# Layer normalisation of a hidden tile moved from VectorE to ScalarE in a graph network's first MLP

## The edit

VectorE no longer computes (h - mean) * rstd on the 128x512 tile. It computes shift = -mean * rstd, one number per row, at the head of iteration g for tile g-2. ScalarE then computes h * rstd + shift in place, with scale and bias per row. ScalarE does this for tile g+1 ahead of the GELU of tile g. VectorE additionally waits, before it overwrites a mean or a shift in its three-deep buffer, until ScalarE has normalised the tile that used it.

```diff
--- before.py
+++ after.py
@@ -169,6 +169,7 @@
     bcol = take(2)
     hmv = take(6).rearrange("p (b s) -> p b s", b=3)
     hrstd = take(4)
+    hshift = take(4)
     mean_var = take(TILES * 2)[:, :].rearrange("p (t s) -> p t s", t=TILES)
     rstd = take(TILES + 1)[:, 0:TILES]
     shift = take(TILES + 1)[:, 0:TILES]
@@ -351,6 +352,7 @@
     s_hve = sem("hidden_variance_plus_eps_ready")
     s_hrs = sem("hidden_rstd_ready")
     s_hn = sem("hidden_normalised")
+    s_hsh = sem("hidden_shift_ready")
     s_hnT = sem("hidden_transposed")
     s_gel = sem("gelu_ready")
     s_o = sem("mlp_product_ready")
@@ -739,7 +741,17 @@
         act.wait_ge(s_w, 16 * 6)
         act.wait_ge(s_ast[0], 16 * 2)
         act.wait_ge(s_ast[1], 16 * 2)
+        def normalise(g):
+
+            n = g % 3
+            act.wait_ge(s_hsh, g + 1)
+            act.activation(hid[n], hid[n], ACT.Identity, bias=hshift[:, n:n + 1], scale=hrstd[:, n:n + 1])\
+                .then_inc(s_hn, 1)
+
+        normalise(0)
         for g in range(TILES):
+            if g + 1 < TILES:
+                normalise(g + 1)
             gelu(g)
             if g == DEG_GELU:
                 act.wait_ge(s_dgr, 1)
@@ -1380,6 +1392,13 @@
 
         dve.wait_ge(s_w, 16 * 5)
         for g in range(TILES + 4):
+            if 2 <= g < TILES + 2:
+                n = (g - 2) % 3
+                dve.wait_ge(s_hrs, g - 1)
+                if g >= 5:
+                    dve.wait_ge(s_hn, g - 4)
+                dve.scalar_tensor_tensor(out=hshift[:, n:n + 1], in0=hmv[:, n, 0:1], scalar=-1.0,
+                                         in1=hrstd[:, n:n + 1], op0=ALU.mult, op1=ALU.mult).then_inc(s_hsh, 1)
             if g < TILES:
                 b = g % 3
                 if g >= 3:
@@ -1401,12 +1420,10 @@
             if g < TILES:
                 dve.wait_ge(s_hb, g + 1)
                 dve.bn_stats(hstat, hid[b]).then_inc(s_hbn, 1)
-            if 2 <= g < TILES + 2:
-                n = (g - 2) % 3
-                dve.wait_ge(s_hrs, g - 1)
-                dve.tensor_scalar(hid[n], hid[n], hmv[:, n, 0:1], hrstd[:, n:n + 1], ALU.subtract, ALU.mult)                    .then_inc(s_hn, 1)
             if g < TILES:
                 dve.wait_ge(s_hbn, g + 1)
+                if g >= 3:
+                    dve.wait_ge(s_hn, g - 2)
                 dve.bn_aggr(hmv[:, b, :], hstat).then_inc(s_hmv, 1)
                 dve.wait_ge(s_hmv, g + 1)
                 dve.tensor_scalar(hrstd[:, b:b + 1], hmv[:, b, 1:2], LN_EPS, None, ALU.add).then_inc(s_hve, 1)
```

## What the kernel has to compute

```python
agg = jax.ops.segment_sum(x[src], dst, num_segments=N_NODES)
h = (1.0 + eps) * x + agg
h = h @ W1 + b1                                   # 3125 x 512
mu = jnp.mean(h, axis=-1, keepdims=True)
var = jnp.var(h, axis=-1, keepdims=True)
h = (h - mu) * jax.lax.rsqrt(var + LN_EPS) * ln_g + ln_b
h = jax.nn.gelu(h, approximate=False)
return h @ W2 + b2
```

## Baseline

| what | before |
|---|---|
| device time, median of 3 runs | 1425.71 us (1425.18 to 1426.45) |
| the profiled execution's own time | 1425.04 us |
| its span in the profile | 1423.2 us |
| TensorE (PE) busy | 1256.9 us, 88% |
| VectorE (DVE) busy | 962.0 us, 68% |
| ScalarE (ACT) busy | 519.5 us, 36% |
| mean granted clock of TensorE | 0.941 of full |
| first MLP, W1 product of tile 0 to the next aggregation | about 304 to 416 us of the span |

### Profiler output for the unedited kernel

The page is one execution under the profiler, slowest core; times in us unless marked ns, Lnnn a source line. Parts: engine busy times, 40 slices in busy tenths (PEclk is TensorE's granted clock), DMA queues, the critical chain, the costliest instruction groups (busy, mean ns, idle before and its releaser), DMA issues.

```text
span 1423.2 us, 20568 instructions
## 1 busy us (share of the span) xinstructions
PE 1256.9 (88%) x5884; PEld 718.2 (50%) x5884; DVE 962.0 (68%) x3035; ACT 519.5 (36%) x935; POOL 64.7 (5%) x72
## 2 busy tenths in 40 slices
PE   3777687799869999995999999989999999749997
PEld 1223233355457777773555555445555544437775
DVE  8999888876752333434888888858888888742332
ACT  7566676643450010003533333444333334430100
POOL 3000000001320000002000000000000000020000
PEclk9978878899979999996999999999999999979999
DMA  6000000047610000107133333330333330960011
GB/s 181 1 1 1 10 1 10 10 142 297 276 28 0 0 1 22 25 0 160 26 81 67 79 81 81 81 81 17 74 73 81 81 87 2 404 237 0 0 37 36
DMA packets 194883, 102.30 MB, mean 72 GB/s; under 512 B 161671, under 2 KB 186478, under 8 KB 194798
## 3 DMA queue, kind: packets, MB, share of 16 engines
q1 hardware_dynamic: 194798, 101.36, 25.0%
HBM read 30.44 MB, written 26.67 MB: 40 GB/s over the span
## 4 chain that ended last, share of the span: by engine, by line
PE 73%; DVE 17%; issue 4%; DVEq 3%; ACT 2%; DMA 0%; SPq 0%; POOL 0%; ACTq 0%
PE psum L907 24%; PE psum L1058 19%; PE psum L1068 19%; DVE adjacency L1288 6%; DVE arena L1261 4%; PE psum L988 2%; PE psum L949 2%; PE psum L854 2%; PE psum L872 2%; DVEq L1288 1%; DVEq L1277 1%; PE psum L1039 1%; PE psum L937 1%; DVE arena L1256 1%; PE psum L926 1%
## 5 line engine op out<-in xcount | busy, mean ns | idle before, releaser
L907 PE MATMUL psum<-adjacency,arena 128*128 (+1 forms) x2500 | 349.5, 301 | 26.2 <-issue 17.3
L1058 PE MATMUL psum<-arena 128*128 (+1 forms) x700 | 307.1, 541 | 1.5 <-ACT arena L780 1.5
L907 PEld LDWEIGHTS psum<-adjacency,arena 128*128 128x128 f16 x2500 | 244.0, 98 | 125.8 <-issue 24.7
L1068 PE MATMUL psum<-adjacency,arena 128*128 128x448 f32 x700 | 300.1, 538 | 3.4 <-DVE adjacency L1590 3.4
L1590 DVE CUSTOM_DVE_ANT_0 adjacency<-adjacency 128x448 f32<-128x448 f32 x350 | 213.9, 623 | 19.6 <-PE psum L1058 9.1
L1583 DVE CUSTOM_DVE_ANT_0 adjacency<-adjacency,psum 128x448 f32<-128x448 f16 x350 | 215.0, 617 | 9.4 <-PE psum L1058 5.7
L872 PE MATMUL psum<-arena 125*128 125x500 f16 x400 | 159.6, 462 | 67.0 <-DVE arena L1261 64.8
L795 ACT ACTIVATE adjacency<-adjacency,arena 128x448 f32<-128x448 f32 x350 | 197.3, 655 | 44.4 <-DVE arena L1607 44.4
L1068 PEld LDWEIGHTS psum<-adjacency,arena 128*128 128x128 f32 x700 | 132.3, 189 | 133.6 <-issue 112.5
L673 ACT ACTIVATE arena<-psum 128x500 f16<-128x500 f32 x276 | 158.9, 588 | 93.1 <-PE psum L872 53.4
L1058 PEld LDWEIGHTS psum<-arena 128*128 128x128 f32 x700 | 129.0, 189 | 123.0 <-issue 107.9
(11 more groups left out here) (181 smaller groups left out, 819.9 us busy)
## 6 DMA issues: line engine op xcount, KB each, us to landing
adjacency_by_src<-adjacency SPq DMA_DIRECT2D x5, 4000.0 KB, 23.1
adjacency<-adjacency_by_src SPq DMA_DIRECT2D x2, 8800.0 KB, 25.5
adjacency<-adjacency SPq DMA_DIRECT2D x1, 4000.0 KB, 17.5
x_after_l<-arena SPq DMA_DIRECT2D x10, 320.0 KB, 11.2
arena<-x_after_l SPq DMA_DIRECT2D x10, 320.0 KB, 3.5
arena<-in_x SPq DMA_DIRECT2D x8, 320.0 KB, 4.2
adjacency<-adjacency_by_src SPq DMA_DIRECT2D x1, 2400.0 KB, 10.2
early_aggregates<-arena SPq DMA_DIRECT2D x4, 320.0 KB, 2.4
```

What stands on the lines that cost most here:

```text
L907: last = pe.matmul(psum[:, bank, 0:HALF], parts_of(p)[:, tt // BT, k, tt % BT, :], A[:, tt, ds(c * BW + h * HALF, HALF)], start=start, sto ...
L1058: pe.matmul(psum[:, j % SBANKS, 0:SW], HT[:, j * P:(j + 1) * P], HT[:, ds(c * SW, SW)], start=True, stop=True).then_inc(s_s, 1)
L1068: pe.matmul(psum[:, 5 + b, 0:SW], H[:, j, :], Z[b][:, j, :], start=(j == 0), stop=(j == TILES - 1))\
```

## A guess before measuring

The prediction took TensorE's idle time in the first layer's MLP as the bound on the gain. Its terms, 0.6, 0.9, 2.5 and zero in the tail, made 4.0 us off 1425.7 us: 1421.8 us, range 1418.8 to 1425.2 us.

## On the chip

Change in run time: -0.41%.

| what | before | after |
|---|---|---|
| device time, median | 1426.12 us (1425.18 to 1428.22, 6 runs) | 1420.49 us (1418.88 to 1422.25, 6 runs) |
| ratio after/before | | 0.9959, 95% interval 0.9947 to 0.9971 |
| the profiled execution's own time | 1425.04 us | 1422.25 us |
| its span | 1423.2 us | 1420.5 us |
| first W1 product starts | 303.68 us | 303.76 us |

A forecast was written before the change was run, and what follows sets the result against it.

The forecast's parts named there:

- a cap of 5.5 us: Whole kernel: the terms sum to 4.0 us, and the gain is at most 5.5 us off 1425.7 us.
- TensorE's idle time in this stage is what can be earned: First layer's MLP: gain only where TensorE idles, 1.20 us at 330 to 345 us, 3.20 us at 375 to 390 us.
- the place matters more than the load: VectorE's program: the shift at the iteration's head matters more than losing 0.53 us and gaining about 0.18 us per tile.
- TensorE becomes the limit at 2.41 us per tile: MLP tiles: ScalarE needs about 2.2 us per tile, below TensorE's 2.41 us (2.98 less 0.57), so TensorE limits.
- ScalarE's pass, estimated at 0.65 to 0.7 us: ScalarE's added 128x512 pass per tile: 0.65 to 0.7 us, a little below the 0.74 us of a 640-column pass.
- The start of the stage, counted as 0.6 us: Start of the first layer's MLP stage: about 0.6 us gained.
- The wait near 335 us, counted as 0.9 us: TensorE's idle time near 335 us: about 0.9 of the 1.20 us gained.
- The stretch from 370 to 393 us, counted as 2.5 us: From 370 to 393 us: five tiles at up to 0.57 us, less 0.9 us, plus part of 1.49 us; about 2.5 us.
- The tail, counted as zero: After 393 us: ScalarE's three more passes, about 2.0 us, against 2.15 us idle before the last GELU; zero gain.
- The route to slower: ScalarE's queue sets the tail, GELU behind late normalise stalls output products; 2 us lost, 1427.7 us; chance of slower 0.08.

## Looking back

### Why the prediction was right, and where its sizes were off

**Outcome.** The forecast was 1421.8 us, 4.0 us faster, in a range of 1418.8 to 1425.2 us. Measured were 1420.49 us against 1426.12 us, 5.6 us faster. The forecast's sum also had a cap of 5.5 us, and the stage gained 6.0 us. The main cause is the position of the hand-over in VectorE's in-order program: the transposes had waited for a normalise that stood behind the residual add and the statistics of a later tile, and now they wait for nothing that stands there. With the normalise left on VectorE and only moved to the head of its iteration, the MLP stage shrank from 112.7 to 103.5 us and the kernel took 1417.35 us against 1425.24 us, more gain than the change itself has. With the pass on ScalarE but the shift, the one number per row that this pass needs, left behind the statistics, the stage grew to 130.5 us and the kernel took 1443.47 us.

**That TensorE's idle time in this stage is what can be earned: right.** TensorE's waits for the transposes between 370 and 392 us were 0.57 us in six tiles and 1.49 us in one, 4.91 us in all. After the change the products there waited 1.46 us: 1.14 us for ScalarE's copy of the degree rows and 0.32 us for one GELU.

**That the place matters more than the load: right.** With 0.41 us of useless work per tile put back on VectorE behind the statistics the stage took 106.73 us, the changed kernel's 106.69 us, and the kernel 1422.02 us, still 0.26% faster than before. That the stages agree so closely is partly chance, since the first transposes came 0.52 us earlier in that run. From the first transposes to the first split the stage took 83.42 us before, 78.52 us after the change and 79.53 us with the load put back. So with ScalarE's pass in place about 1.0 of the 4.9 us gained there hangs on VectorE's relief. With the normalise on VectorE at the head of its iteration, and so with no relief at all, the same part took 78.41 us.

**That TensorE becomes the limit at 2.41 us per tile: near in size, wrong in kind.** The tile period was 2.46 us (four tiles in 9.84 us) where it had been 2.98 us, and TensorE was busy for 9.39 of the 9.84 us. But 2.41 us isn't what TensorE needs: a tile before which nothing was waited for took 2.19 us (transposes at 376.04 and 378.23 us). By the rows, the period was set by a loop through three engines. ScalarE's pass and the GELU behind it let the output product run, VectorE adds the residual to it and takes the statistics, and only then comes the shift for a later pass:

```profile
376.89 0.81 ACT L748 ACTIVATE arena<-arena 128x512 f32<-128x512 f32 x1 [0.61 <-DVE arena L1400]
377.62 1.48 ACT L734 ACTIVATE arena<-psum,arena 128x128 f32<-128x128 f32 x4
...
379.15 1.16 PE L961 MATMUL psum<-arena 128*128 128x128 f32 x8 [0.32 <-ACT arena L734]
...
380.35 0.29 DVE L1418 TENSOR_TENSOR arena<-arena,psum 128x128 f32<-128x128 f32 x1 [0.60 <-PE psum L961]
...
381.57 0.16 DVE L1400 SCALAR_TENSOR_TENSOR arena<-arena 128x1 f32<-128x1 f32 x1
...
381.76 0.81 ACT L748 ACTIVATE arena<-arena 128x512 f32<-128x512 f32 x1 [0.38 <-DVE arena L1400]
```

L748 is ScalarE's normalise, L734 GELU, L961 the output product, L1418 the residual add, L1400 the shift. The loop closes in 4.87 us (376.89 to 381.76) and spans two tiles, 2.44 us per tile. With 0.41 us of work put back on VectorE it closed in 5.07 us.

**ScalarE's pass, estimated at 0.65 to 0.7 us: too low.** It took 0.813 us for 128x512 fp32, and with 1.5 us of GELU about 2.3 us per tile, still under 2.46 us. The Trainium skill, "ScalarE: Activation LUTs", section "What ACT_TABLE_LOAD costs", gives 186 ns, 93 ns for each per-row operand and 0.833 ns per column; an estimate by that is 799 ns with scale and bias per row, and the trace's 813 ns agrees. VectorE did the same tile in 532 ns. The Trainium skill, "VectorE: DVE Perf Modes", section "The perf-mode tier table (the rule you actually need)", has a single-source fp32 operation in SBUF at twice the rate of one with two tensors; the trace agrees in direction, 532 ns for this pass against 690 ns for the bias add of the same size, which also reads PSUM.

**The start of the stage, counted as 0.6 us: too high.** From the first W1 product to the first transposes it was 6.60 us before and 6.37 us after, 0.23 us less. ScalarE could not begin when the shift was there (308.59 us), since its program still waited for a store of earlier aggregates to land. The ACT row:

```profile
309.27 0.81 ACT L748 ACTIVATE arena<-arena 128x512 f32<-128x512 f32 x1 [7.43 <-DMA early_aggregates<-arena]
```

That wait had always been in ScalarE's program, but the first thing behind it, a GELU, started only at 311.05 us. Work moved to another engine inherits the waits at the place it is moved to. In a second profile of the changed kernel the store landed later, the first pass began at 309.51 us, and the first transposes came 6.90 us into the stage, 0.30 us later than before the change. With the normalise on VectorE at the head of its iteration they came at 5.68 us.

**The wait near 335 us, counted as 0.9 us: right.** TensorE's idle time from 330 to 345 us fell from 1.20 to 0.36 us, 0.84 us.

**The stretch from 370 to 393 us, counted as 2.5 us: the term that was mis-sized.** The first split started 90.02 us into the stage before and 84.89 us after, 5.13 us earlier; less 0.23 and 0.84 us that leaves 4.06 us. The prediction counted five waits of at most 0.57 us and part of the 1.49 us wait, and took off 0.9 us because GELU now follows the next tile's normalise. The rows show six such waits and the whole 1.49 us, 4.91 us, and all of them went. The 0.9 us was about right: 0.32 us were lost at the output product that waited for a GELU, and ScalarE's copy of the degree rows held up TensorE for 1.14 us, against 0.32 us with the normalise on VectorE at the head of its iteration, so 0.82 us more. The waits account for 3.45 of the 4.06 us (4.91 less 1.46). The other 0.6 us lies in no wait that the trace marks. The order itself is a gain: with GELU first the stage took 110.46 us instead of 106.69 us, because then the transposes wait for GELU and normalise in series.

**The tail, counted as zero: right in kind, off by 0.87 us.** From the first split to the next aggregation it took 22.67 us before and 21.80 us after. The prediction set three passes, 2.0 us, against 2.15 us in which ScalarE had idled. ScalarE's idle time in the tail fell by 2.49 us, from 3.21 us (2.15 us before the last GELU, 1.06 us before the last split) to 0.72 us, so the passes cost 1.6 us net. A comparison with another kernel divides it differently. The hand-over no longer stands behind the bias add, the residual add and the statistics, which takes 3.2 us off (19.45 us with VectorE's normalise moved to the head of its iteration). ScalarE's three extra passes between splits and GELUs give 2.35 us back (21.80 less 19.45 us, by the same comparison).

**The route to slower didn't come.** It said that GELU behind a late normalise stalls the output products. That mechanism exists: with the shift left behind the statistics the loop of normalise, GELU, output product, residual add and statistics closed in 4.44 us in most tiles, and the kernel took 1443.47 us. It needs the late shift, which the change doesn't have.

**No term for TensorE's clock.** Behind the stage TensorE has been idle for 7.0 us and starts the next aggregation at the lower of its two levels. Windows of the changed kernel (length, PE, PEld, DVE, ACT, POOL, granted clock, DMA share, GB/s):

```profile
413.00:416.00 3.00, 3.00 (x13) 1.62 (x11) 0.00 (x0) 0.00 (x0) 0.00 (x0) 0.50 0.03 5
416.00:419.00 3.00, 3.00 (x24) 2.30 (x23) 1.14 (x4) 0.00 (x0) 0.00 (x0) 0.98 0.00 0
```

The other 1.8 of the 3.2 us stay unexplained. The profiles lie only 2.7 us apart in their spans, the medians 5.6 us; the profiled execution of the changed kernel was also the slowest of its six (1422.25 us).

### What to carry to other kernels

When an engine with an in-order program is named as the releaser, look first at what stands ahead of the releasing instruction that it doesn't need, and move it up; only then ask for another engine. Here the move alone gained 8 us, the change of engine with it 5 us, and the change of engine without the move lost 18 us. Write down the loop through all engines that each order closes (here 2.44, 2.95, 2.98 or 4.44 us per tile; a loop that spans two tiles counts half for each) and compare it with what the busiest engine needs for a tile when it waits for nothing (here TensorE's 2.19 us), since the larger of the two is the period.

### What the runs showed that was not expected

VectorE's add of a constant to a 128x512 fp32 tile took 410 ns, while its subtract and multiply with two per-row operands on the same tile took 532 ns.

Two kernels with stages of nearly the same length differed in the medians by more than the stage: 1420.49 and 1420.93 us for the changed kernel, 1422.02 us with the extra add. The intervals of their ratios overlap (0.9947 to 0.9971 and 0.9964 to 0.9984), so this difference isn't certain. With the GELUs first, the stage was 2.2 us shorter than before and the time was the same (0.9997). In the profiles of these two, as in both of the changed kernel, the next aggregation ran at the lower clock for 5.5 to 5.9 us, and the rest of the span took 1008.8 to 1010.1 us; in the kernel before and in those with the reordered VectorE or the late shift it did so for 2.7 to 3.5 us, and the rest took 1006.6 to 1007.5 us. The idle stretch ahead of it was 7.0 to 7.2 us in all of them, so its length doesn't tell them apart. What decides it stays open.
